# A convolution stage whose statistics, x preparation and leaky steps are divided among the engines in another way

## The edit

The sums of x and x squared (squares on ScalarE, adds on VectorE and GpSimd, one group at a time) become `bn_stats` instructions on VectorE, one for each of the 64 columns of 32 groups, 128 elements each, and a longer `boundary`. GpSimd subtracts the mean and multiplies for two groups at once, in different turns, and takes over the low part of x from VectorE. The three pieces of the relu and leaky steps become two. The corner, rest-of-columns and w/r copies of the high and low parts are joined into one instruction each. The lags go from 6 to 10, the loop turns four groups in one body, and the order of the steps in the turns of ScalarE and VectorE changes.

```diff
 # constants and buffers
+SPAN = 32
+PART = SPAN * JG // 2
+    PARTS_Z = ((0, 2), (2, 3))
+    NCH = G // SPAN
-        acc_x = sb("acc_x", [P, JG, W])
-        acc_sq = sb("acc_sq", [P, JG, W])
+        parts = sb("parts", [P, NCH, W, 6])
+        means2 = sb("means2", [P, NCH, W, 2])
-        sq = sb("sq", [P, 2, JG, W])
-        xn = sb("xn", [P, 2, JG, W])
-        XD = [sb(f"x16_{q}", [P, 2, JG, W], F16) for q in ("hi", "lo")]
+        xc = sb("x_less_mean", [P, 2 * JG, W])
+        xn = sb("xn", [P, 2, 2 * JG, W])
+        XD = [sb(f"x16_{q}", [P, 2, 2 * JG, W], F16) for q in ("hi", "lo")]
...
-        FIRST = 10
-        LAG = 6
+        FIRST = 12
+        LAG = 10
...
-            AHEAD = LPI + 4
+            AHEAD = LPI + 10
 # GpSimd
...
-            def lead(k, s, stats_too):
-                g, on = gated(k, 0)
-                if on:
-                    wait(pool, s_xl, g - 1)
...
-                if on and stats_too:
-                    add_x(g + G)
-                g, on = gated(k, 4)
+            def lead(k, u, stats_too):
+                g, on = gated(k, 8)
+                s = u % 2
                 if on:
                     pool.wait_ge(s_zh, g + 1)
                     wait(pool, s_wmm, g - 1)
                     pool.tensor_tensor(ZD[1][:, s].rearrange("p a b -> p (a b)"), zk[:, s],
                                        ZD[0][:, s].rearrange("p a b -> p (a b)"), ALU.subtract).then_inc(s_zl, 1)
...
+                    pool.wait_ge(s_zl, g + 1)
+                    pool.tensor_tensor(ZC16[:, s], Z16[:, s, :, CG:CG + 1, MAIN:UP].broadcast_to([P, 2, CG, REM]),
+                                       corner_mask.rearrange("p (a c r) -> p a c r", a=1, r=REM)
+                                       .broadcast_to([P, 2, CG, REM]), ALU.mult).then_inc(s_zc, 1)
+                st = stats[:, bass.ds(state["n"] % 2, 1)]
+                if s == 0:
+                    g, on = gated(k, 0)
+                    if on:
+                        wait(pool, s_xn, g // 2)
+                        pool.sem_inc(s_pass, 1)
+                        pool.tensor_tensor(xc[:], ring[:, slot(g, 2), :],
+                                          st[:, :, 0:1, :].rearrange("p a b w -> p (a b) w").broadcast_to([P, 2 * JG, W]),
+                                          ALU.subtract).then_inc(s_xc, 1)
+                else:
+                    g, on = gated(k, 1)
+                    if on:
+                        pool.wait_ge(s_xc, g // 2 + 1)
+                        wait(pool, s_xl, (g - 2) // 2)
+                        pool.sem_inc(s_pass, 1)
+                        pool.tensor_tensor(xn[:, u // 2], xc[:],
+                                          st[:, :, 1:2, :].rearrange("p a b w -> p (a b) w").broadcast_to([P, 2 * JG, W]),
+                                          ALU.mult).then_inc(s_xn, 1)
+                    g, on = gated(k, 3)
+                    if on:
+                        pool.wait_ge(s_xh, g // 2 + 1)
+                        pool.tensor_tensor(XD[1][:, 1 - u // 2], xn[:, 1 - u // 2], XD[0][:, 1 - u // 2],
+                                          ALU.subtract).then_inc(s_xl, 1)
 # ScalarE: square() is gone; in lead, in this order
...
+                g, on = gated(k, 7)
+                if on:
+                    for n, (a, b) in enumerate(PARTS_Z):
+                        act.wait_ge(s_zmm, 2 * g + n + 1)
+                        wait(act, s_zk, 2 * (g - 1) + n + 1)
+                        act.activation(zr[:, a:b], z_ps[:, a:b, 0:3 * UP], ACT.Relu, scale=0.2).then_inc(s_zr, 1)
...
+                    act.activation(WR[0][:, o], wr_ps[:, 0:(CG + 1) * H], ACT.Copy).then_inc(s_wh, 1)
...
+                    act.activation(ZT16[:, s], Z16[:, s, :, 0:CG, MAIN:UP], ACT.Copy).then_inc(s_zt, 1)
 # VectorE
-            def add_sq(q, s):
-                dve.wait_ge(s_sq, q + 1)
-                wait(dve, s_asq, q)
-                dve.tensor_tensor(acc_sq[:], acc_sq[:], sq[:, s], ALU.add).then_inc(s_asq, 1)
...
+            def part(n, k, u):
+
+                if u == 0:
+                    x_loaded(dve, n * G + k // SPAN * SPAN + (SPAN - 1))
+                for w in range(2):
+                    col = k % SPAN * 2 + w
+                    dve.bn_stats(parts[:, bass.ds(k // SPAN, 1), bass.ds(col, 1), :].rearrange("p a w f -> p (a w f)"),
+                                 ring[:, bass.ds((n % 2) * PAIRS + (k // SPAN) * (SPAN * JG), SPAN * JG), bass.ds(col, 1)]
+                                 .rearrange("p j w -> p (j w)")).then_inc(s_part, 1)
...
+                dve.tensor_reduce(sums[:, 0, :], mean.rearrange("p a w o f -> p w a (o f)"), AX.XY, ALU.add).then_inc(s_sum, 1)
+                dve.tensor_tensor(means2[:], mean.rearrange("p a w o f -> p a w (o f)"),
+                                  mean.rearrange("p a w o f -> p a w (o f)"), ALU.mult).then_inc(s_sum, 1)
...
-                    dve.tensor_tensor(XD[1][:, o], xn[:, o], XD[0][:, o], ALU.subtract).then_inc(s_xl, 1)
...
 # TensorE: the same matmuls
                 for c in range(3):
-                    wait(pe, s_zk, 3 * (g - 1) + c + 1)
+                    if c != 1:
+                        wait(pe, s_zk, 2 * (g - 1) + c // 2 + 1)
...
-                for lag, step, par in ((5, rows_down, o), (6, cols_down, s), (3, cols_up, o), (2, rows_up, s)):
+                for lag, step, par in ((9, rows_down, o), (10, cols_down, s), (6, cols_up, s), (4, rows_up, u)):
```

More of the change, by code:

```diff
@@ L93, in conv_phase @@
         zk = sb("z_leaky", [P, 2, 9 * UP])
[L94 to L98, removed]
+        Z16 = sb("z16", [P, 2, 2, 9, UP], F16)
+        ZD = [Z16[:, :, q] for q in range(2)]
+        ZT16 = sb("zt16", [P, 2, 2, CG, REM], F16)
+        ZT = [ZT16[:, :, q] for q in range(2)]
+        ZC16 = sb("zc16", [P, 2, 2, CG, REM], F16)
+        ZC = [ZC16[:, :, q] for q in range(2)]
+        WR = [sb(f"w16_{q}", [P, 2, (CG + 1) * H], F16) for q in ("hi", "lo")]
+        WD = [t[:, :, 0:CG * H] for t in WR]
+        RD = [t[0:CG * REM, :, CG * H:] for t in WR]
         ob = sb("out_sb", [P, 2, JG, W])
@@ L102, in conv_phase @@
         z_ps = ps("z_ps", [P, 3, 512])
-        w_ps = ps("w_ps", [P, 512])
-        r_ps = ps("r_ps", [P, 512])
+        wr_ps = ps("w_ps", [P, 2 * 512])
+        w_ps, r_ps = wr_ps[:, 0:512], wr_ps[:, 512:]
         o_ps = ps("o_ps", [P, 512])
@@ L108, in conv_phase @@
         s_zero, s_ld = sem("zeroed"), [sem("x_loaded_even"), sem("x_loaded_odd")]
[L109 to L112, removed]
+        s_part, s_sum = sem("parts_ready"), sem("sums_ready")
+        s_mom, s_momr, s_var, s_std, s_stat = (sem("moments_mm"), sem("moments_read"), sem("var_ready"),
+                                               sem("std_ready"), sem("stats_ready"))
         s_xc, s_xn, s_xh, s_xl = sem("x_centered"), sem("x_normed"), sem("x_hi"), sem("x_lo")
         s_vmm, s_vh, s_vl = sem("v_mm"), sem("v_hi"), sem("v_lo")
-        s_zmm, s_zr, s_zk, s_zh, s_zl, s_zc = (sem("z_mm"), sem("z_relu_done"), sem("z_leaky_done"),
-                                               sem("z_hi"), sem("z_lo"), sem("z_corner"))
-        s_zt, s_clip = [sem("z_rest_cols_hi"), sem("z_rest_cols_lo")], sem("z_clipped")
+        s_zmm, s_zr, s_zk = sem("z_mm"), sem("z_relu_done"), sem("z_leaky_done")
+        s_zh, s_zl, s_zc, s_zt = sem("z_hi"), sem("z_lo"), sem("z_corner"), sem("z_rest_cols")
+        s_clip = sem("z_clipped")
         s_wmm, s_wh, s_wl = sem("w_mm"), sem("w_hi"), sem("w_lo")
@@ L128, in over_groups @@
             for k in range(FIRST):
[L129 to L132, removed]
+                lead(k, k % 4, NI > 1)
+            with eng.Fori(FIRST // 4, G // 4) as i:
+                for u in range(4):
+                    lead(i * 4 + u, u, NI > 1)
             if NI > 2:
@@ L135, in over_groups @@
                     boundary(n)
-                    with eng.Fori(0, G // 2) as i:
-                        lead(n * G + i * 2, 0, True)
-                        lead(n * G + i * 2 + 1, 1, True)
+                    with eng.Fori(0, G // 4) as i:
+                        for u in range(4):
+                            lead(n * G + i * 4 + u, u, True)
             if NI > 1:
                 boundary(NI - 1)
-                with eng.Fori((NI - 1) * G // 2, NG // 2) as i:
-                    lead(i * 2, 0, False)
-                    lead(i * 2 + 1, 1, False)
+                with eng.Fori((NI - 1) * G // 4, NG // 4) as i:
+                    for u in range(4):
+                        lead(i * 4 + u, u, False)
             for k in range(NG, NG + LAG):
-                lead(k, k % 2, False)
+                lead(k, k % 4, False)
         def live(k):
@@ L153, in gated, with slot @@
             return g, live(g)
[L155 to L162, removed]
+        def slot(k, n=1):
+            return bass.ds((k % (2 * G)) * JG, n * JG)
         def x_loaded(eng, q):
@@ L207, in _ @@
                     load(m, m % 2, False)
-            sp.wait_ge(s_zero, 3)
```

(171 more changed lines are left out.)

## What the kernel has to compute

```python
def _ln_c(v, eps=1e-6):            # norm over the 512 channels of each pixel
    m = jnp.mean(v, axis=1, keepdims=True)
    s = jnp.var(v, axis=1, keepdims=True)
    return (v - m) / jnp.sqrt(s + eps)

def _L0_conv_ref(x, bias, up_filter, down_filter):
    y = _upfirdn2d_sep(x, up_filter, 2, 1, (11, 10, 11, 10), 4.0)   # 64 -> 138, rows then columns, 12 taps
    y = y + bias[None, :, None, None]
    y = jnp.where(y >= 0, y, y * 0.2) * sqrt(2)
    y = jnp.clip(y, -256.0, 256.0)
    return _upfirdn2d_sep(y, down_filter, 1, 2, (0, 0, 0, 0), 1.0)  # 138 -> 64

x = x + _L0_conv_ref(_ln_c(x), conv_bias, up_filter, down_filter)
t = _to_tokens(x)
t = t + _L0_ffn_ref(_ln_t(t), gate_w, gate_b, w1, w3, w2)
x = _from_tokens(t, x)
```

## Baseline

| what | before |
|---|---|
| device time, median of 3 | 6954.39 us |
| span of the profiled execution | 7205.7 us |
| PE busy over the span | 5290.9 us, 73% |
| DVE busy | 4809.2 us, 67% |
| ACT busy | 3731.1 us, 52% |
| POOL busy | 5025.0 us, 70% |
| convolution stage | to about 3340 us of the span |
| z_lo (GpSimd), busy in all | 1321.3 us, 512 times |
| z_leaky (DVE), busy in all | 860.3 us, 1536 times |

### One profiled run, no edit

One profiled execution on the slowest core, in us unless ns is written; L12 is line 12 of the kernel. 1 busy time (PEld: TensorE's weight loads), 2 busy tenths in 40 slices (PEclk: granted clock), 3 DMA queues, 4 the chain that ended last, 5 costly groups with the idle time before them and its releaser, 6 DMA issues. The chain is left out here.

```text
span 7205.7 us, 197350 instructions
## 1 busy us (share of the span) xinstructions
PE 5290.9 (73%) x62188; PEld 3696.1 (51%) x62189; DVE 4809.2 (67%) x10522; ACT 3731.1 (52%) x7395; POOL 5025.0 (70%) x4936
## 2 busy tenths in 40 slices
PE   3788888888888888886211122259999999999984
PEld 3666666666666666675211122235555555555544
DVE  8999999999999999886333444634544555445531
ACT  5777777777777777785111111224444444444431
POOL 5778988889989988885565665236666666666641
PEclk9999999999999999998555555579999999999996
DMA  5223223233323323222522212358888888788868
GB/s 122 79 78 85 84 84 85 85 87 90 85 83 85 85 83 85 65 72 88 55 55 62 67 55 74 110 127 176 174 170 172 172 177 177 170 172 172 176 128 315
DMA packets 872328, 822.32 MB, mean 114 GB/s; under 512 B 592019, under 2 KB 658451, under 8 KB 872213
## 3 DMA queue, kind: packets, MB, share of 16 engines
q1 hardware_dynamic: 726656, 505.49, 24.7%
q0 software_dynamic: 143936, 315.03, 21.8%
q10 hardware_dynamic: 1620, 0.64, 0.0%
HBM read 380.23 MB, written 440.75 MB: 114 GB/s over the span
## 5 line engine op out<-in xcount | busy, mean ns | idle before, releaser
L271 POOL TENSOR_TENSOR z_lo<-z_leaky,z_hi 128x1242 f16<-128x1242 f32 x512 | 1321.3, 2581 | 244.6 <-ACT z_hi L339 244.6
L1183 POOL DMA_INDIRECT tokens<-e_y,e_scatter_ids x512 | 797.9, 1558 | 631.2 <-ACT e_y L1229 514.1
L960 POOL DMA_INDIRECT slot_tokens<-r_tid_u,r_idx x676 | 709.8, 1050 | 631.2 <-issue 472.7
L314 ACT ACTIVATE z_relu<-z_ps 128x414 f32<-128x414 f32 x1536 | 788.3, 514 | 425.9 <-PE z_ps L471 410.0
L471 PE MATMUL z_ps<-c_up_cols_hi,v_hi 128*128 128x138 f16 (+1 forms) x5120 | 994.0, 237 | 0.0
L427 DVE SCALAR_TENSOR_TENSOR z_leaky<-z_ps,z_relu 128x414 f32<-128x414 f32 x1536 | 860.3, 580 | 197.3 <-ACT z_relu L314 181.8
L471 PE MATMUL z_ps<-c_up_cols_lo,v_hi 128*128 128x138 f16 (+1 forms) x5120 | 980.6, 232 | 0.0
L471 PE MATMUL z_ps<-c_up_cols_hi,v_lo 128*128 128x138 f16 (+1 forms) x5120 | 979.1, 232 | 0.0
L1296 PE MATMUL e_h_ps<-e_xt_hi,e_w_hi 128*128 128x512 f16 x2048 | 777.1, 379 | 1.0 <-DVE e_xt_lo L1249 1.0
L1296 PE MATMUL e_h_ps<-e_xt_lo,e_w_hi 128*128 128x512 f16 x2048 | 777.0, 379 | 0.0
L1296 PE MATMUL e_h_ps<-e_xt_hi,e_w_lo 128*128 128x512 f16 x2048 | 777.0, 379 | 0.0
(11 more groups left out here) (225 smaller groups left out, 17327.1 us busy)
## 6 DMA issues: line engine op xcount, KB each, us to landing
e_w_f<-w_dram SPq DMA_DIRECT2D x192, 512.0 KB
normed_rows<-zeros SPq DMA_DIRECT2D x132, 576.0 KB, 4.9
tokens<-zeros SPq DMA_DIRECT2D x132, 512.0 KB, 4.8
x_ring<-x_dram SPq DMA_DIRECT2D x128, 512.0 KB, 4.1
out_dram<-out_sb SPq DMA_DIRECT2D x512, 128.0 KB, 2.0
normed_rows<-r_rows SPq DMA_DIRECT2D x28, 1152.0 KB
r_xs<-out_dram SPq DMA_DIRECT2D x29, 1024.0 KB
tokens<-r_xt SPq DMA_DIRECT2D x28, 1024.0 KB
```

What stands on the lines that cost most here:

```text
L271: pool.tensor_tensor(ZD[1][:, s].rearrange("p a b -> p (a b)"), zk[:, s], ZD[0][:, s].rearrange("p a b -> p (a b)"), ALU.subtract).then_in ...
L314: act.activation(zr[:, c], z_ps[:, c, 0:3 * UP], ACT.Relu, scale=0.2).then_inc(s_zr, 1)
L960: pool.indirect_dma_start(slots, bass.IndirectOffsetOnAxis(ap=idx[:, s, i, k:k + 1], axis=0), tid_u[:, s, i:i + 1], None, bounds_check=E * ...
L1183: pool.indirect_dma_start(xtok, bass.IndirectOffsetOnAxis(ap=scatter_ids[:, s, t:t + 1], axis=0), yb[:, s, t], None, compute_op=ALU.add).t ...
```

## Timing with the edit

The kernel needs nearly the same time, 0.37% more.

The kernel before took 6939.78 us (median of 11 runs, 6923.58 to 6955.26), the changed one 6965.31 us (11 runs, 6960.19 to 6969.88). The ratio is 1.0037, 95% interval 1.0026 to 1.0047: slower by 0.4%, where the prediction had a time 5.6% shorter than 6954 us. The span of its profiled execution is 6958.8 us.

The account below looks back on a forecast made before the run. It took GpSimd to bound the convolution stage at about 5.45 us a group: 448 groups by 0.84 us save 376 and the last 64 by 0.25 save 16, so 6954 becomes 6565 us, range 6450 to 6740.

Parts of the forecast that it names:

- GpSimd then sets the pace: Convolution stage: after the change GpSimd is the limit, with 5.1 us of work, about 5.45 us a group with waits.
- term of waits: Convolution stage: 0.2 to 0.4 us a group of waits, put on top of GpSimd's 5.1 us.
- VectorE stops being the limit by work: Convolution stage: VectorE (DVE), busy 93% of 6.29 us a group, falls to about 5 us and is no longer the limit.
- the way to be slower that the prediction named: Statistics instructions on VectorE read elements 256 bytes apart; at over 0.9 us each, 6.4 us a group, about 7000 us; slower 0.04.
- GpSimd's terms: GpSimd's work a group: z_lo 2.59 us, three 512-element steps per two groups 2.0, joined corner step 0.5; sum 5.1 us.
- The last image saves 16 us: Last image, which needs no statistics adds: its 64 groups get 0.25 us shorter each, 16 us in all.
- The start and the end cancel: First statistics pass some 20 us shorter, given back by a pipeline four groups deeper and a longer boundary (eight times).

## Looking back

### Why the prediction was wrong

**The main cause.** From 400 to 2900 us (392 groups) the change freed 0.96 us of VectorE, 0.87 us of ScalarE and 0.60 us of GpSimd a group, and nearly all of it turned into waiting, because it also moved the clip of z from right behind the leaky steps to behind v_lo and w_lo in VectorE's turn. v_lo and w_lo are VectorE's splits of the products of other groups. ScalarE's turn ends with z_hi, the high half of z, which needs the clip, and only then comes the next group's relu, which VectorE's leaky step needs. The ring relu, leaky, v_lo, w_lo, clip, z_hi, rest columns, relu took 6.42 us in one lap of the last image and 6.31 us on average between the boundaries of images, so the pace stayed at the old 6.4 us a group, boundaries included. With the clip alone put back in front of v_lo and w_lo, and all the rest of the change kept, the kernel took 6420.08 us, 0.9284 of the kernel before (0.9266 to 0.9302), where the changed one is at 1.0037. That is 1.0 us a group. With the clip put back by one place only, between v_lo and w_lo, it took 6656.63 us. With VectorE's late clip kept and ScalarE's z_hi moved behind the next relu it took 6565.75 us.

Two things make the ring long, and the runs don't part them. One is the order: v_lo and w_lo start 1.38 us of the lap. The other is a hold-up: at its late place every clip began during GpSimd's subtract or multiply and ended 0.66 us after it, which made it 1234 ns long on average, where it had been 808 at the median. By the traces this is 0.4 us of the 6.31 us, some 220 us of the kernel's time as an estimate (0.43 by 512). No kernel was run that keeps the late clip and spares it this hold-up.

The Trainium skill says in "PSUM — Partial Sum Buffer", section "Engine vs sequencer instructions", that the queues of ScalarE, VectorE and GpSimd are strict FIFO. The trace agrees: from 1500 to 2500 us ScalarE stood 351.7 us at z_hi while the next relu, whose z was ready (it stood 0.2 us in all once its turn came), stood behind it.

**"GpSimd then sets the pace", at about 5.45 us a group: the step that failed.** The prediction added each engine's busy time, took the largest sum, GpSimd's 5.1 us, and put 0.2 to 0.4 us of waits on top. That term of waits was too small: GpSimd waited 1.2 us a group for z_hi alone and was 79% busy, and the ring of ScalarE and VectorE set the pace at 6.31 us. The prediction quoted neither the order of the steps in the two turns nor the sum around them, though the diff shows the clip's new place. With half of GpSimd's x_lo step taken away the time stayed where it was (1.0049, 1.0031 to 1.0067, against 1.0037). With the clip in front the pace was 5.31 us, below the 5.45 forecast, with GpSimd 97% and VectorE 99% busy. Both shares hold time in which one engine stands in front of the other, so this doesn't show that GpSimd set the pace there.

**VectorE stops being the limit by work: right.** Its busy share fell from 93% to 78%. The prediction put its work at about 5 us a group, and it was 4.98. The two statistics instructions took 363 ns each, where 200 to 300 was estimated without a row behind it, and far from the 900 ns of the way to be slower that the prediction named. They lie in VectorE's idle time ahead of the leaky steps and cost nothing here: the lap is 6.31 us in the images with them and 6.30 in the last one without.

**GpSimd's terms: right in sum.** Subtract and multiply of 512 elements took 1273 and 1276 ns, x_lo 1725 (1200 to 1500 was put), the joined corner step 470, z_lo 2469: 5.07 us a group, where 5.1 was put. That x_lo came out long was made up by z_lo, 2469 ns and not 2590.

**The last image saves 16 us: wrong way.** It had no statistics before either, so little of the gain reached it. Its lap went from 5.81 us (5.7 in the prediction, by a count of matmuls) to 6.30, and from its first output tile to its last it took 384.3 us instead of 361.5, 23 us more. It is the clearest sign in the two traces, since next to nothing of the gain covers the cost there.

**The start and the end cancel: wrong.** The prediction had the first statistics pass some 20 us shorter, which the deeper pipeline and the longer boundary would give back. The first output tile came 20 us later (136.9 us against 117.2). Of these, 11 us lie ahead of the first subtract of the mean (100.5 us against 89.2): the pass itself ended 8 us later, not 20 earlier, and the boundary took 3 us more. From that subtract to the first output tile it took 36.4 us instead of 28.0, 8 us more.

**Two leaky pieces instead of three.** They were not tried alone. Both pieces stayed in the kernel that took 6420.08 us, so they don't stand in the way of that time; whether they cost or save something is open.

### What to carry to other kernels

In a software pipeline over in-order engines, write down for each pair of engines the steps from one engine's step back to itself one turn later, and add up the starts around this ring beside each engine's busy time; the pace can't be shorter than the longer of the two. Two engines that wait for each other once a turn, while no other engine's semaphore makes them wait, are such a ring, and any step that is put between a producer and the hand-over adds to every turn, even on an engine that is idle a fifth of the time. Check as well whether the durations in the ring hold a hidden wait: here 0.4 us of the clip's busy time was. Hand over first (here: clip first), and do what nobody in the ring waits for afterwards.

### What the runs showed of the hardware

The clip (128 x 1242 float32 within SBUF, a tensor_scalar) has no fixed duration: 808 ns at the median of the kernel before, 1197 in the changed one, and with the clip in front of v_lo and w_lo 811 at the median and 2.02 us in the turn shown. DVE, then GpSimd, of that kernel:

```profile
1602.36 2.02 DVE L415 TENSOR_SCALAR z_leaky<-z_leaky 128x1242 f32<-128x1242 f32 x1
```

```profile
1601.17 2.55 POOL L247 TENSOR_TENSOR z<-z_leaky,z 128x1242 f16<-128x1242 f32 x1
1603.79 0.91 POOL L250 TENSOR_TENSOR zc<-z,c_corner_mask_hi 128x160 f16<-128x160 f16 x1
1604.67 1.27 POOL L259 TENSOR_TENSOR x_less_mean<-x_ring,stats 128x512 f32 x1
```

The clip ends at 1604.38, 0.66 us after GpSimd's z_lo (1603.72): it ran for most of its own 0.81 us once z_lo was through. The corner step, 470 ns in the changed kernel, started during the clip and ended 0.3 us after it. It is the same 0.66 us as behind GpSimd's subtract and multiply in the changed kernel. No semaphore ties these instructions together; they are of different groups. The hold-up goes the other way as well: with the clip between v_lo and w_lo, a clip that began at 1610.05 us took 0.78 us, and GpSimd's subtract, which began at 1610.16, took 1.81 instead of 1.27. The Trainium skill says in "SBUF — State Buffer", section "Who interferes with whom", that a tensor_scalar can take the port pair that VectorE and GpSimd share, and that whichever issues first has it for the whole instruction while the other blocks fully. The durations agree with it. The busy time of an engine therefore counts standing in front of this port as work: VectorE's 99% in the kernel with the clip in front holds some 0.6 us a group (mean of 1403 ns against 808) that are not work.
